# A fused Mamba, RWKV and mixture-of-experts kernel: sums ahead of jobs, a moved dt bank, B in two parts, and the norm shift on GpSimd

## The chip, the cores and the metric

The kernel runs on one core of a Trainium2 chip. The metric is the device time of one execution in microseconds, where lower is better. All arithmetic runs on the chip; the host only lays the weights out.

## The reference, cut to what matters

The program is a two-layer network on 4 sequences of 1024 tokens of width 128. The first layer (the long stage) is a macaron: half an RWKV channel mix, a Mamba block, half a channel mix again, with a layer norm ahead of each. Then come mixture-of-experts, attention and mixture-of-experts again, which the change doesn't touch. The Mamba block is

```python
xz = jnp.einsum('bld,ed->bel', hidden_states, W_in)        # x and z, 256 channels each
xc = gate[0] * silu(conv4(x)) + gate[1] * silu(conv4(x, dilation=2))
x_dbl = xT @ W_x.T                                         # dt_low (64), B (16), C (16)
delta = softplus(dt_low @ W_dt.T + b_dt)
def step(h, inp):                                          # 1024 steps, 256 x 16 states
    dA = exp(dlt_t[:, :, None] * A)
    h = h * dA + dlt_t[:, :, None] * B_t[:, None, :] * x_t[:, :, None]
    y_t = einsum('bdn,bn->bd', h, C_t)
y = (y + D_param * xT) * silu(z);  out = y @ W_out.T
```

## The kernel before, in words

The long stage is `macaron_phase`. Tokens are cut into 8 chunks of 512 (two per sequence). A chunk has 32 tiles: 2 blocks of 128 channels by 16 states. A tile i passes through all engines. TensorE (PE) spreads one row of B over 128 partitions into PSUM (`spread`, L1079). VectorE (DVE) multiplies it by u (`drive`, L863) and scans 512 steps (`scan`, L876). ScalarE (ACT) has made the decays four tiles ahead (`decays`, L626). GpSimd (POOL) multiplies the state by C (`read_state`, L459), which SP has broadcast from memory, and PE turns and sums the products in PSUM (`accumulate`, L1084). There are four state slots, four read slots and two drive banks.

Each engine runs one hand-written loop over all 256 tiles. In window w (the 32 tiles of chunk w) it slips in jobs at fixed tiles t: those of chunk m = w + 1 (convolution, z, low, B and C, dt, softplus), of chunk c = w + 2 (first norm and channel mix, second norm) and of chunk p = w - 1 (output projection, second half of the channel mix). An engine works its list strictly in order, so a job that waits holds up everything behind it. In PE's loop, tile i issues `spread(i + 1)`, then the jobs of t, then `sums(i)`, which accumulates tile i - 2.

A norm is `stats` on DVE, `root` on ACT (a Sqrt with a table of its own), `scale` on DVE (reciprocal L822, then the shift -mean / std, L824), `normalise` on ACT (four activations, L519), `turn_norm` on PE (four transposes, L997), and a copy on ACT. B and C come out of one product with three copies of their weights (L1061) and are kept as three bfloat16 parts: ACT makes a high part (L582), DVE a remainder (`bc_first`, L847 and L848), ACT the middle part (L591), DVE the last (`bc_second`, L855); spread multiplies all three by a bfloat16 pick of 96 rows. dt of block 0 goes to bank 0 and of block 1 to bank 1, where B and C stand too, so `project_dt(m, 1)` at t = 20 waits until DVE has read them:

```python
def project_dt(m, blk):
    pe.wait_ge(low_copied, m + 1)
    if blk == 1:
        pe.wait_ge(c_copied, m + 1)
        pe.wait_ge(bc_rest_ready, m + 1)
```

Ahead of the loop, ACT takes the roots of chunks 1 to 7 before it normalises chunk 0 for the second time, and both blocks of chunk 0 go through softplus before tile 0.

## Time and profile before

| | us |
|---|---|
| median of 3 runs (2123.09 to 2130.71) | 2126.76 |
| the profiled execution | 2128.19 |
| its span, first to last instruction | 2126.5 |
| long stage: first scan starts, last scan starts | 83.19, 743.49 |
| DVE, PE, ACT, POOL busy over the whole span | 1383.4, 1685.3, 1031.5, 798.1 |

The stage of the change is the first third of the span. In a row of a timeline the first number is the start, the second the duration, both in us, and the bracket tells how long the engine had been idle and who released it. PE rows give modelled ends. One and the same matmul takes about 0.39 us at the higher level of TensorE's clock (2.4 GHz) and 0.63 us at the lower one (1.2 GHz).

### The profile page before, as it was taken

To read this page: it belongs to the slowest core of one execution; us is meant where nothing else is said; L and a number is where in the kernel's file an instruction comes from. 1 tells how busy PE (TensorE), PEld (TensorE's weight loads), DVE (VectorE), ACT (ScalarE), POOL (GpSimd) and SP (SyncE) were. 2 spreads that over 40 slices of the span, in tenths; PEclk is the share of its full clock that TensorE was granted. 3 is DMA by queue.
4 is the path that set the end of the run, shared out by engine and by line. 5 is a ranking of instruction groups with operands and counts; after the bars stand their busy time and mean duration, and the time that the engine had idled before them with its cause. 6 is when DMAs were issued, how large, how long until landed. Compare 5 with 4: busy or idle time off the path is not lost. (4 is left out here: it accounts for less than half of the span.)

```text
span 2126.5 us, 38904 instructions
## 1 busy us (share of the span) xinstructions
PE 1685.3 (79%) x11130; PEld 1418.6 (67%) x11131; DVE 1383.4 (65%) x2988; ACT 1031.5 (49%) x2235; POOL 798.1 (38%) x834
## 2 busy tenths in 40 slices
PE   4678778687686653988369999999999999729883
PEld 3446556466464442877259999889999899628772
DVE  3488888888898917333447677677776776573334
ACT  3776767767765421555234344333343433315551
POOL 0466657657576504777210010010001000047773
PEclk8878798798886665999769999999999999759997
DMA  2133333333243330111300000000000000101115
GB/s 75 59 100 111 99 96 115 89 105 111 89 123 107 109 134 9 50 48 47 95 0 1 0 0 0 0 0 0 0 0 0 0 0 0 40 9 48 48 49 134
DMA packets 83024, 111.69 MB, mean 53 GB/s; under 512 B 11546, under 2 KB 44766, under 8 KB 82432
## 3 DMA queue, kind: packets, MB, share of 16 engines
q1 hardware_dynamic: 71920, 91.00, 14.1%
q0 software_dynamic: 9216, 17.85, 3.1%
q10 hardware_dynamic: 1808, 1.90, 0.3%
q8 instruction: 35, 0.57, 0.1%
q14 instruction: 45, 0.37, 0.1%
HBM read 95.76 MB, written 15.99 MB: 53 GB/s over the span
## 5 line engine op out<-in xcount | busy, mean ns | idle before, releaser
L459 POOL TENSOR_TENSOR taps_in<-mac_state,mac_c_all 128x512 f32<-128x512 f32 x256 | 328.1, 1284 | 154.4 <-DVE mac_state L876 100.7
L1930 ACT ACTIVATE attn_probs<-attn_ps_s,attn_neg_max 128x128 f32<-128x128 f32 (+7 forms) x258 | 190.8, 740 | 368.7 <-DVE attn_neg_max L1968 283.1
L1853 PE MATMUL attn_ps_o<-attn_v,attn_pT 128*128 x2304 | 303.3, 277 | 2.3 <-issue 1.4
L1853 PEld LDWEIGHTS attn_ps_o<-attn_v,attn_pT 128*128 128x128 f32 x2304 | 277.5, 192 | 7.8 <-issue 5.8
L1827 PE MATMUL attn_ps_s<-attn_xk,attn_y 128*128 (+1 forms) x1158 | 267.9, 358 | 1.1 <-ACT attn_probs L1930 1.1
L1968 DVE TENSOR_REDUCE attn_neg_max<-attn_ps_s 128x1 f32<-128x128 f32 (+7 forms) x258 | 194.1, 752 | 73.1 <-PE attn_ps_s L1829 70.6
L626 ACT ACTIVATE mac_decay<-mac_delta,neg_a 128x512 f32<-128x512 f32 x256 | 178.3, 715 | 91.4 <-DVE mac_state L876 87.8
L1777 POOL CAST attn_m<-attn_m_all 128x256 fp32r (+1 forms) x33 | 13.2, 402 | 547.6 <-PE attn_ps_p L1797 545.4
L1598 ACT ACTIVATE experts_hT<-experts_ps_h,experts_b 128x128 f32<-128x128 f32 x576 | 164.6, 369 | 104.5 <-PE experts_ps_h L1565 104.5
L863 DVE TENSOR_TENSOR mac_bank<-mac_u,mac_bank 128x512 f32<-128x512 f32 x256 | 174.4, 681 | 59.6 <-PE mac_bank L1079 57.3
L1827 PEld LDWEIGHTS attn_ps_s<-attn_xk,attn_y 128*128 128x128 f32 x1158 | 195.5, 191 | 26.4 <-issue 1.3
L1079 PE MATMUL mac_bank<-mac_bc,mac_pick 96*128 96x512 bf16 x256 | 115.9, 453 | 110.7 <-DVE mac_state L876 106.1
L1084 PE MATMUL mac_bank<-ident,taps_in 128*128 128x128 f32 x1024 | 187.3, 322 | 20.1 <-POOL taps_in L459 20.1
L2005 DVE COPY attn_pT<-attn_ps_t 128x512 f32<-128x512 f32 (+3 forms) x384 | 198.3, 544 | 2.7
L1084 PEld LDWEIGHTS mac_bank<-ident,taps_in 128*128 128x128 f32 x1024 | 153.8, 170 | 55.7 <-POOL taps_in L459 33.1
L876 DVE TENSOR_TENSOR_SCAN mac_state<-mac_decay,mac_carry,mac_bank 128x512 f32<-128x512 f32 x128 | 163.8, 1280 | 11.9 <-issue 0.4
L1841 PE MATMUL attn_ps_t<-ident,attn_probs 128*128 128x128 f32 x1152 | 169.9, 275 | 0.0
L1537 POOL DMA_INDIRECT expert_rows<-experts_ys,target x144 | 150.3, 1044 | 51.1 <-issue 39.9
L1575 PE MATMUL experts_ps_y<-w,experts_hT 128*128 x1152 | 166.1, 288 | 1.0 <-ACT experts_hT L1598 0.9
L1565 PE MATMUL experts_ps_h<-experts_xT,experts_w 128*128 128x128 f32 x1152 | 165.2, 288 | 0.3 <-issue 0.3
L876 DVE TENSOR_TENSOR_SCAN mac_state<-mac_decay,mac_bank 128x512 f32<-128x512 f32 x128 | 156.2, 1220 | 13.4 <-ACT mac_decay L626 2.1
L1525 POOL DMA_INDIRECT experts_xs<-token_rows,source x144 | 140.6, 977 | 54.2 <-issue 36.6
(252 smaller groups left out, 2936.7 us busy)
## 6 DMA issues: line engine op xcount, KB each, us to landing
mac_c_all<-c_rows SPq DMA_DIRECT2D x256, 256.0 KB, 3.2
combine_rows<-expert_rows SPq DMA_DIRECT2D x32, 256.0 KB, 5.2
w<-in_w SPq DMA_DIRECT2D x2, 2048.0 KB, 10.0
experts_xs<-token_rows,source POOLq DMA_INDIRECT x144, 2.5
expert_rows<-experts_ys,target POOLq DMA_INDIRECT x144, 2.3
x<-in_hidden SPq DMA_DIRECT2D x8, 256.0 KB, 8.2
token_rows<-mac_stage SPq DMA_DIRECT2D x8, 256.0 KB, 3.8
token_rows<-ln_stage SPq DMA_DIRECT2D x8, 256.0 KB, 2.7
```

What stands on the lines that cost most here:

```text
L459: pool.tensor_tensor(read[:, i % READS, :], state[:, i % STATES, :], c_all[:, i % CSLOTS, :], ALU.mult)\
L626: act.activation(decay[:, i % DECAYS, :], delta[:, q % 2, blk, :], ACT.Exp, scale=g.neg_a[:, blk, n:n + 1]).then_inc(decay_ready, 1)
L863: dve.tensor_tensor(bank[:, BANK_DRIVE + i % 2, :], u[:, q % 2, blk, :], bank[:, BANK_DRIVE + i % 2, :], ALU.mult).then_inc(driven, 1)
L876: dve.tensor_tensor_scan(state[:, i % STATES, :], decay[:, i % DECAYS, :], bank[:, BANK_DRIVE + i % 2, :], initial, ALU.mult, ALU.add).the ...
L1084: last = pe.matmul(bank[:, BANK_Y, j * P:(j + 1) * P], source[:, j * P:(j + 1) * P], ident[:, :], start=(first and j == 0), stop=final, is ...
L1575: last = pe.matmul(ps_y[:, m, 0:D], hT[:, m, c, :], g.w2[:, bass.ds(e * F + c * D, D)], start=(c == 0), stop=(c == FC - 1))
L1827: pe.matmul(ps_s[:, i % 2, lo:wide], y[:, slot, one, i * P:(i + 1) * P], xk[:, b % 2, two, lo:wide], start=(k == 0), stop=(hi < n and k == 2))
L1841: last = pe.transpose(ps_t[:, u % 2, (j - lo) * P:(j - lo + 1) * P], probs[:, s % 2, j * P:(j + 1) * P], g.ident[:, :])
L1853: last = pe.matmul(ps_o[:, 0:D], pT[:, s % 2, j * P:(j + 1) * P], v[:, G % 2, j, (s // TB) * D:(s // TB + 1) * D], start=(j == 0), stop=(j ...
L1930: act.activation(probs[:, s % 2, 0:n], ps_s[:, s % 2, 0:n], ACT.Exp, bias=neg_max[:, s % 2:s % 2 + 1], accum_out=row_sum[:, s % 4:s % 4 + ...
L1968: dve.tensor_reduce(neg_max[:, s % 2:s % 2 + 1], ps_s[:, s % 2, 0:(s % TB + 1) * P], AX.X, ALU.max, negate=True).then_inc(max_ready, 1)
L2005: dve.tensor_copy(pT[:, s % 2, lo * P:hi * P], ps_t[:, u % 2, 0:(hi - lo) * P])\
```

## The change

1. PE's loop issues `sums(i)` right behind `spread(i + 1)` and ahead of the jobs, and the catch-up behind a block's first tiles is cut in two (tiles 3 and 4 instead of three sums at tile 4).
2. dt of block 1 goes to bank 7 (the z bank); its wait on DVE is replaced by one on `zs_ready`.
3. B and C are kept as two float32r parts: one ACT copy, one DVE subtraction. `bc_first`, `bc_second` and `split_bc_rest` go. The pick is float32r, 64 rows.
4. The shift moves from DVE to GpSimd as two instructions (`make_shift`), at t = 15 and 26.
5. Ahead of the loop, chunk 0 is taken through its norm and convolution before ACT takes the root for chunks 1 to 7. Only block 0 passes softplus before tile 0; block 1, the z activations and the norm of chunk 2 follow in window 0, whose other jobs come two tiles later. A Sqrt on a spare tile and an earlier place of the first statistics precede the first norm; seven weight loads move from ACT's queue to SP's, behind two of the eight input loads.
6. Some jobs of chunk p come earlier (gate_z at t = 1, back-turn at 3, projection at 5, sum at 7).

```diff
+            def make_shift(k, c):                       # on GpSimd
+                pool.wait_ge(rstd_ready[k], c + 1)
+                pool.tensor_tensor(shift[k][:, :], mv[k][:, :, 0], rstd[k][:, :], ALU.mult).then_inc(shift_steps[k], 1)
+                pool.wait_ge(shift_steps[k], c + 1)
+                pool.tensor_scalar(shift[k][:, :], shift[k][:, :], -1.0, None, ALU.mult).then_inc(norm_ready[k], 1)
...
             for i in range(TILES):                      # on GpSimd
                 read_state(i)
...
-                    if t == 26:
+                    if t == 25 + late:
                         make_delta(m, 0)
-                    if t == 28:
+                    if t == 29 + late:
                         make_delta(m, 1)
+                if p >= 0:
+                    if t == 15:
+                        make_shift(2, p)
+                    if t == 26:
+                        make_shift(3, p)
+                if c < CHUNKS:
+                    if t == 26 + late // 2:
+                        make_shift(1, c)
...
             def split_bc(m):                            # on ACT
                 act.wait_ge(bc_summed, m + 1)
-                act.wait_ge(bc_ready, m)
-                act.activation(bc_hi[:, :], bank[0:3 * BC, 1, :], ACT.Copy).then_inc(bc_split, 1)
                 if m >= 2:
                     act.wait_ge(b_spread, PER * (m - 1))
-                act.activation(bc[0:BC, m % 2, :], bank[0:BC, 1, :], ACT.Copy)
+                act.activation(bc[:, m % 2, :], bank[0:2 * BC, 1, :], ACT.Copy).then_inc(bc_split, 1)
...
-            def split_bc_rest(m):
-                act.wait_ge(bc_rest_ready, m + 1)
-                act.activation(bc_mid[2 * BC:3 * BC, :], bc_rest[2 * BC:3 * BC, :], ACT.Copy).then_inc(bc_low_split, 1)
-                act.activation(bc[BC:2 * BC, m % 2, :], bc_rest[BC:2 * BC, :], ACT.Copy).then_inc(bc_low_split, 1)
...
             act.wait_ge(halo_zero, 1)                   # ACT ahead of the loop
             split(0)
+            root(0, 1)
             normalise(0, 1)
...
             softplus_exp(0, 0)
             softplus_excess(0, 0)
-            split_bc_rest(0)
-            softplus_exp(0, 1)
-            softplus_excess(0, 1)
-            for blk in range(NB):
-                softplus_ln(0, blk)
+            softplus_ln(0, 0)
             root(1, 1)
-            normalise(1, 1)
             act.wait_ge(neg_a_ready, 1)
             for i in range(AHEAD):
                 decays(i)
+            skip_term(0)
+            normalise(1, 1)
             copy_turned(1, 1)
             split(1)
...
+                if w == 0:                              # in ACT's loop
+                    if t == 1:
+                        softplus_exp(0, 1)
+                        softplus_excess(0, 1)
+                    if t == 2:
+                        normalise(0, 2)
+                    if t == 3:
+                        softplus_ln(0, 1)
+                    if t == 5:
+                        silu_z(0, 0, BANK_POST)
+                        silu_z(0, 1, BANK_Z)
...
-                dve.wait_ge(rstd_ready[k], c + 1)       # DVE, scale
-                dve.scalar_tensor_tensor(out=shift[k][:, :], in0=mv[k][:, :, 0], scalar=-1.0, in1=rstd[k][:, :],
-                                         op0=ALU.mult, op1=ALU.mult).then_inc(norm_ready[k], 1)
...
-            def bc_first(m):
-            def bc_second(m):
+            def bc_low(m):
                 dve.wait_ge(bc_split, m + 1)
+                dve.tensor_tensor(bc[BC:2 * BC, m % 2, :], bank[BC:2 * BC, 1, :],
+                                  bc[BC:2 * BC, m % 2, :].bitcast(F32), ALU.subtract).then_inc(bc_ready, 1)
...
             def project_dt(m, blk):                     # on PE
                 pe.wait_ge(low_copied, m + 1)
-                if blk == 1:
-                    pe.wait_ge(c_copied, m + 1)
-                    pe.wait_ge(bc_rest_ready, m + 1)
-                pe.matmul(bank[:, blk, :], g.w_dt[:, blk * P:(blk + 1) * P], low[:, :],
+                if blk == 1 and m > 0:
+                    pe.wait_ge(zs_ready, 2 * m + 2)
+                pe.matmul(bank[:, BANK_Z * blk, :], g.w_dt[:, blk * P:(blk + 1) * P], low[:, :],
...
-                if n == 4:                              # sums, on PE
-                    for k in range(i - 4, i - 1):
-                        accumulate(k)
-                elif n not in (2, 3) and i >= LAG:
+                if n == 3:
+                    accumulate(i - 3)
+                elif n == 4:
+                    accumulate(i - 3)
+                    accumulate(i - 2)
+                elif n != 2 and i >= LAG:
                     accumulate(i - LAG)
...
                 if i + 1 < TILES:
                     spread(i + 1)
+                sums(i)
+                late = 2 if w == 0 else 0
...
                 if t == 24:
                     turn_back(2 * w, BANK_Z)
-                sums(i)
```

## Rows read from the trace of the kernel before

**Rows 1.** Groups of VectorE instructions, 83 to 750 us: count, busy, mean, idle.
```profile
L863 DVE TENSOR_TENSOR mac_bank<-mac_u,mac_bank 128x512 f32<-128x512 f32 x255 | 173.7, 681 | 58.2 <-PE mac_bank L1079 57.3
L876 DVE TENSOR_TENSOR_SCAN mac_state<-mac_decay,mac_carry,mac_bank 128x512 f32<-128x512 f32 x128 | 163.8, 1280 | 11.9 <-issue 0.4
L876 DVE TENSOR_TENSOR_SCAN mac_state<-mac_decay,mac_bank 128x512 f32<-128x512 f32 x128 | 156.2, 1220 | 13.4 <-ACT mac_decay L626 2.1
L824 DVE SCALAR_TENSOR_TENSOR mac_shift<-mac_mv,mac_rstd 128x4 f32<-128x4 f32 x20 | 16.7, 837 | 0.7
L855 DVE TENSOR_TENSOR mac_bc<-mac_bc_rest,mac_bc_mid 32x512 bf16<-32x512 f32 x7 | 4.8, 683 | 0.2
```

**Rows 2.** Waits of VectorE, 83 to 750 us: total, times, longest.
```profile
DVE mac_bank L863 <- PE mac_bank L1079: 57.3, 39, 4.2
```

**Rows 3.** Timeline ahead of the loop and at its first tiles.
```profile
28.16 0.16 DVE L824 SCALAR_TENSOR_TENSOR mac_shift<-mac_mv,mac_rstd 128x4 f32<-128x4 f32 x1
...
37.23 0.32 ACT L507 ACTIVATE mac_std<-mac_mv,mac_eps 128x28 f32<-128x28 f32 x1 [9.97 <-DVE mac_mv L796]
37.45 1.63 ACT L519 ACTIVATE mac_stage<-x,mac_shift,mac_rstd 128x128 f32<-128x128 f32 x4
...
41.65 2.08 PE L1034 MATMUL mac_bank<-mac_xn,mac_taps_hi 128*128 128x512 f32 x4 [1.40 <-ACT mac_xn L551]
...
71.69 0.69 ACT L598 ACTIVATE mac_ex<-mac_bank,b_dt 128x512 f32<-128x512 f32 x1
...
83.19 1.22 DVE L876 TENSOR_TENSOR_SCAN mac_state<-mac_decay,mac_bank 128x512 f32<-128x512 f32 x1 [1.63 <-ACT mac_decay L626]
...
90.43 0.70 DVE L863 TENSOR_TENSOR mac_bank<-mac_u,mac_bank 128x512 f32<-128x512 f32 x1 [4.11 <-PE mac_bank L1079]
...
98.82 1.28 ACT L626 ACT_TABLE_LOAD   x1
```

**Rows 4.** Timeline where chunk 1 begins, its tiles 0 and 2.
```profile
161.55 0.68 DVE L863 TENSOR_TENSOR mac_bank<-mac_u,mac_bank 128x512 f32<-128x512 f32 x1
...
163.82 1.12 PE L1084 MATMUL mac_bank<-ident,taps_in 128*128 128x128 f32 x4 [2.39 <-POOL taps_in L459]
...
169.76 0.69 DVE L863 TENSOR_TENSOR mac_bank<-mac_u,mac_bank 128x512 f32<-128x512 f32 x1 [2.30 <-PE mac_bank L1079]
```

**Rows 5.** Timeline of the dt job of chunk 1's window.
```profile
218.09 2.04 PE L1070 MATMUL mac_bank<-mac_low,w_dt 64*128 64x512 f32 x2 [3.67 <-DVE mac_bc_rest L848]
...
224.12 0.70 DVE L863 TENSOR_TENSOR mac_bank<-mac_u,mac_bank 128x512 f32<-128x512 f32 x1 [4.08 <-PE mac_bank L1079]
```

**Rows 6.** Timeline of the two norms late in the same window.
```profile
239.41 3.18 ACT L519 ACTIVATE mac_stage<-x,mac_shift,mac_rstd 128x128 f32<-128x128 f32 x8 [0.22 <-DVE mac_shift L824]
...
243.03 1.91 PE L997 MATMUL mac_bank<-ident,mac_stage 128*128 128x128 f32 x8
...
246.41 0.67 DVE L863 TENSOR_TENSOR mac_bank<-mac_u,mac_bank 128x512 f32<-128x512 f32 x1
```

**Rows 7.** Timeline, the last scan.
```profile
743.49 1.28 DVE L876 TENSOR_TENSOR_SCAN mac_state<-mac_decay,mac_carry,mac_bank 128x512 f32<-128x512 f32 x1
```

**Rows 8.** Three products' lines: count, duration in ns min/median/max, first and last start.
```profile
L1079 PEld LDWEIGHTS mac_bank<-mac_bc,mac_pick x256: 95/98/152, 72.5 to 740.9; 96*128 96x128 bf16 x128
L1079 PE MATMUL mac_bank<-mac_bc,mac_pick x256: 376/389/634, 72.5 to 740.9; 96*128 96x512 bf16 x128
...
L1034 PEld LDWEIGHTS mac_bank<-mac_xn,mac_taps_hi x256: 186/188/337, 41.7 to 614.7; 128*128 128x128 f32 x128
L1034 PE MATMUL mac_bank<-mac_xn,mac_taps_hi x256: 387/397/988, 41.7 to 614.9; 128*128 128x512 f32 x128
...
L1070 PE MATMUL mac_bank<-mac_low,w_dt x32: 589/693/1190, 64.7 to 641.4; 64*128 64x512 f32 x32
```

**Rows 9.** Groups of GpSimd instructions over the whole span: busy, mean.
```profile
L455 POOL COPY mac_carry<-mac_state 128x1 f32<-128x1 f32 x128 | 25.9, 203 | 82.0 <-DVE mac_state L876 81.5 <-PE mac_bank L1084 0.2
...
L436 POOL TENSOR_TENSOR mac_low_bits<-mac_ln,mac_low_bits 128x512 f32<-128x512 f32 x16 | 20.4, 1272 | 0.7 <-ACT mac_ln L618 0.7
```

More of the change, by code:

```diff
@@ L242, in macaron_phase @@
         eps = s_.sb("eps", [P, 1])
+        spare = s_.sb("spare", [P, 1])
         fa = [s_.sb(f"fa{f}", [P, 1 + L]) for f in range(2)]
@@ L308, in macaron_phase @@
         rstd_ready = [s_.sem(f"rstd_ready{k}") for k in range(4)]
+        shift_steps = [s_.sem(f"shift_steps{k}") for k in range(4)]
         norm_ready = [s_.sem(f"norm_ready{k}") for k in range(4)]
@@ L398, in keep_rows @@
                              stage[3][:, :, :]).then_inc(rows_kept, 16)
-            for c in range(CHUNKS):
+            load_x(0)
+            load_x(1)
+            for dst, name in g.rest_weights:
+                sp.dma_start(dst, A[name]).then_inc(w_rest_in, 16)
+            for c in range(2, CHUNKS):
                 load_x(c)
@@ L468, in _ @@
                 pool.memset(fa[f][:, 0:1], 0.0).then_inc(made, 1)
-            pool.memset(pick[:, :], 0.0).then_inc(pick_steps, 1)
-            for part in range(3):
+            pool.memset(pick_full[:, :], 0.0).then_inc(pick_steps, 1)
+            for part in range(2):
                 pool.wait_ge(pick_steps, 1 + part)
-                pool.affine_select(out=pick[:, :], in_=pick[:, :], compare_op=ALU.not_equal, fill=1.0,
+                pool.affine_select(out=pick_full[:, :], in_=pick_full[:, :], compare_op=ALU.not_equal, fill=1.0,
                                    base=-BC * part, pattern=[[-1, BC]], channel_multiplier=1).then_inc(pick_steps, 1)
+            make_shift(1, 0)
             rest(0)
-            for blk in range(NB):
-                low_part(0, blk)
-            for blk in range(NB):
-                make_delta(0, blk)
-                make_u(0, blk)
+            low_part(0, 0)
+            make_delta(0, 0)
+            make_u(0, 0)
+            make_shift(1, 1)
             rest(1)
@@ L570, in silu_z @@
                     act.wait_ge(gated_ready, 2 * (m - 2) + blk + 1)
-                act.activation(zsT[:, m % 2, blk, :, :].rearrange("p j c -> p (j c)"), bank[:, BANK_Z, :], ACT.Silu)\
+                act.activation(zsT[:, m % 2, blk, :, :].rearrange("p j c -> p (j c)"), bank[:, at, :], ACT.Silu)\
                     .then_inc(zs_ready, 1)
@@ L597, in softplus_exp @@
                 act.wait_ge(delta_ready, 2 * m)
-                act.activation(ex[:, blk, :], bank[:, blk, :], ACT.Abs, bias=g.b_dt[:, blk:blk + 1])\
+                act.activation(ex[:, blk, :], bank[:, BANK_Z * blk, :], ACT.Abs, bias=g.b_dt[:, blk:blk + 1])\
                     .then_inc(mag_ready, 1)
@@ L601, in softplus_exp @@
                     act.wait_ge(u_ready, 2 * (m - 1))
-                act.activation(delta[:, m % 2, blk, :], bank[:, blk, :], ACT.Relu, bias=g.b_dt[:, blk:blk + 1])\
+                act.activation(delta[:, m % 2, blk, :], bank[:, BANK_Z * blk, :], ACT.Relu, bias=g.b_dt[:, blk:blk + 1])\
                     .then_inc(ramp_ready, 1)
@@ L645, in _ @@
                 act.dma_start(dst, A[name]).then_inc(w_conv_in, 16)
-            for dst, name in g.rest_weights:
-                act.dma_start(dst, A[name]).then_inc(w_rest_in, 16)
             act.wait_ge(made, 3)
+            act.activation(spare[:, :], eps[:, :], ACT.Sqrt)
             root(0, 0)
@@ L651, in _ @@
             copy_turned(0, 0)
+            for blk in range(NB):
+                act.wait_ge(taps_made, blk + 1)
+                act.activation(taps[0][:, blk, :, :].rearrange("p k c -> p (k c)"), g.taps_in[:, blk, :],
+                               ACT.Copy).then_inc(taps_hi, 1)
             relu(0, 0)
@@ L658, in _ @@
             act.activation(neg_a[:, :, :], g.a_log[:, :, :], ACT.Exp).then_inc(gate_exp, 1)
-            for blk in range(NB):
-                act.wait_ge(taps_made, blk + 1)
-                act.activation(taps[0][:, blk, :, :].rearrange("p k c -> p (k c)"), g.taps_in[:, blk, :],
-                               ACT.Copy).then_inc(taps_hi, 1)
+            act.wait_ge(pick_steps, 3)
+            act.activation(pick[:, :], pick_full[:, :], ACT.Copy).then_inc(pick_steps, 1)
             root(1, 0)
-            root(0, 1)
             normalise(1, 0)
@@ L748, in _ @@
                         softplus_exp(m, 1)
[L749 to L752 removed]
+                    if t == 22 + late:
+                        softplus_excess(m, 1)
+                    if t == 24 + late:
                         softplus_ln(m, 0)
                         softplus_ln(m, 1)
[L755 to L758 removed]
```

306 lines of the change are left out of this document (148 added, 158 removed).

## The prediction

> **What bounds the kernel now.** The page's chain of waits reaches back only to the last stage, so I went by stage: first the busy time by slices, to find the long stage; then the groups of VectorE's instructions in it [rows 1]. A tile is one drive and one scan: 0.68 + 1.28 = 1.96 us where the state is carried over, 0.68 + 1.22 = 1.90 where it isn't. 256 tiles make 494 us of the 661.6 between the first scan's start and the last one's end (83.19 to 744.77) [rows 3, 7]. The rest is what VectorE does for other chunks, and its waits. Next the waits of VectorE [rows 2]: all but some 7 us are for one thing, the spread product, 57.3 us in 39 waits. The reader is to see that VectorE is the bound of this stage, that only PE ever makes it wait, and that each microsecond off VectorE's own list counts fully as long as PE's list keeps up. Then the timeline tells where the waits lie. Seven of eight chunks have one of 4.1 to 4.2 us ahead of tile 22, as in [rows 5]: PE stands at dt of block 1, which waits for VectorE's second remainder, with the sums behind it; GpSimd's read slots then stay full. After it come 0.4 to 0.8 us at tile 23. The others are at the chunk's start (0.5 to 2.3 us at tiles 1 and 2 [rows 4]), with a few of 0.2 to 1.1. Last the stretch ahead of the loop [rows 3]: ACT waits 9.97 us for the statistics of seven chunks that nobody needs yet.
>
> **Ahead of the loop.** Chunk 0's second shift was ready at 28.3, and from its normalising to the convolution is 4.2 us (37.45 to 41.65) [rows 3]. With the root of chunks 1 to 7 out of the way the convolution would start at 28.3 + 0.4 (hop over GpSimd) + 4.2 = 32.9. The earlier first norm and the hidden Sqrt table (1.28) give perhaps 2 more: 31.0, so 10.6 earlier. Bounds: 8.5 if none of the 2 comes, 12 if the input loads that are now behind the weights let the taps land earlier. From there to tile 0, ACT's list loses ten activations of about 0.65 (five of softplus of block 1, one Ln, two of the B split, two z activations; 0.69 in [rows 3]) = 6.5, and one normalising with its wait, 1.63 + 0.6: 8.7. Scan 0 starts at 83.19 - 10.6 - 8.7 = 63.9. Then PE holds the spread of tile 1 behind the turn of chunk 1, whose normalising now follows four decays and the skip term: about 5 us after scan 0's start drive 1 begins, at 68.9, and drive 2 at 70.8 (before 90.43, after the wait of 4.11 that goes away with it [rows 3]).
>
> **Chunk 0.** From drive 2 to the next chunk's first drive were 161.55 - 90.43 = 71.1 [rows 3, 4]. Off go two B instructions (1.4), one shift (0.8) and the wait at tile 22 (4.2). On come what was postponed. The z projection of chunk 1 now waits on PE for both z activations of chunk 0; ACT reaches them at t = 5, behind softplus of block 1, a normalising and three table loads of 1.28 [rows 3]: I make it 3.5 late (0 to 6). And the shift at t = 27 stands behind GpSimd's two delta instructions: 2.2 by the reasoning below (0 to 4). 71.1 - 6.4 + 5.7 = 70.4, so chunk 1 starts at 141.2, 20.4 earlier.
>
> **VectorE's own list, chunks 1 to 7** (583.2 us, 161.55 to 744.77 [rows 4, 7]). B in two parts takes 2 of 3 instructions of 0.68 in six windows: 8.2. The shift goes 19 more times at a mean of 0.84: 15.9 [rows 1]; it is 0.16 with GpSimd at rest [rows 3], so nearly all of it is waiting for a GpSimd instruction of 1.27 to end. What is left in its place on VectorE has a PSUM operand or one input, and those rows don't stretch. Cost on VectorE: nothing new.
>
> **The waits, chunks 1 to 7** (47.7 of the 57.3). The wait at tile 22, with that at 23, goes: the z activation it now waits for was done eight tiles ago, and sums stand ahead of the job. Six windows of 4.2 + 0.6 = 29. What is late next? Two things. (a) The chunk's start stays: PE has just done little, its product takes 0.63 instead of 0.39 [rows 8], and the first part of the convolution plus one turn lies between two spreads as before. The part that was GpSimd's lateness (2.39 on PE [rows 4]) gets smaller, but tile 3 now carries two sums, convolution and back-turn, and the projection comes at 5 instead of 8. I take 3.2 a chunk, against 2.8 on average now (1 to 5). (b) The new one. The two norms at t = 26: before, ACT began normalising 1.4 us after scan 26 ended and PE was through 0.8 before drive 30 needed its spread [rows 6]. Now GpSimd comes to the shifts only after read 25, two delta instructions, read 26: 0.05 + 1.27 + 2.6 + 1.27 = 5.2 after scan 25, plus four small instructions at 0.2 with their waits (copy 0.20 [rows 9]), 1.0: that is 4.3 us after scan 26. Behind it on ACT: two normalisings, 3.2 [rows 6]; behind these on PE: the second turn, then spread 30, 1.9 at the lower clock. Spread lands at 9.5, while VectorE is there at 0.4 + 3 x 1.96 = 6.3: a new wait of 3.2 to 3.7 ahead of tile 30, in five windows (0 if GpSimd's small instructions overtake nothing and ACT has slack, 6 if the decays behind the normalisings run dry too); 0.8 in window 6. So 5 x 6.6 + 4.0 + 1.5 = 38.5, 9.2 less than before.
>
> By the Trainium skill, "TensorE: Matmul & The Clock Gate", section "Weight-path perf modes — Fast Weight Load (FWL) and DoubleRow", weights that aren't fp32 load fast and fp32 ones don't, which speaks against item 3. The rows agree as far as they go: 98 ns for the bfloat16 pick, 188 ns for float32r taps [rows 8]. All on the path, 0.09 x 256 would add 23 us and give 2098; but the load lies under the product before it wherever PE is busy, and where PE is idle VectorE isn't waiting for it. My sum takes none.
>
> **The sum.** Last scan's end: 141.2 + 583.2 - 8.2 - 15.9 - 9.2 = 691.1, before 744.8: 53.7 less. Two norms in the tail take a hop over GpSimd, 0.45 each on the path: 52.8 less. The profiled execution took 2128.2 (span 2126.5, median 2126.8, 1.4 under it): 2075.4; I say 2075. Nothing behind the stage is touched.
>
> **The rivals.** (A) The shift's detour is hidden, at t = 26 and 27: then 17 + 0.8 + 2.2 = 20 more come off, 2055. For: ACT's list at t = 27 needs only its decays, four tiles ahead. Against: PE's order, in which the turn stands ahead of spread 30 with 0.8 to spare. (B) PE becomes the bound at the chunk starts: sums plus convolution plus spread fill a tile at the higher clock level, and each job moved to tiles 3 to 8 is in front of a spread. Then some 2.5 more in each of 7 chunks, and only 14 instead of 20 at the start: 17 + 6 = 23, 2098. (C) The dt bank doesn't help, as the activations of the B split or the low part hold PE at the same tile: 29 + 4 don't come, 2108. Against: ACT's list loses three activations there, and the wait's releaser was VectorE. (D) Slower: float32r operands with the picked row broadcast are worked like plain float32. A float32 product is two records of 0.69 in place of one of 0.39 [rows 8], some 0.69 more per spread; PE's tile with jobs is full, so it counts in about 20 tiles of 7 chunks, 97 us: 2170. It decides as soon as PE's tile is longer than 1.96. Against: the convolution has float32r operands and one record of 0.397 [rows 8].
>
> **How the numbers follow.** Forecast 0.50 (2063 to 2087), A 0.22, B 0.17, C 0.05, D 0.05, no effect 0.01. The range holds the first three with the bounds of the start (8.5 to 12, 0 to 6): 2050 to 2100. A measurement of this kernel tells 0.3% (6 us) from no change; only D is slower: faster 0.93, same 0.02, slower 0.05.
>
> **What would show it.** Right: first scan near 64, no wait of over 1 us ahead of tile 22, one of about 3.5 ahead of tile 30 with PE's turn ahead of it, no mac_shift line on VectorE, chunk lengths of 78 to 80. Wrong: PE as releaser at more than 4 tiles a chunk (B), spread product over 0.45 at the higher clock (D), ACT's decays as releaser of scans in chunk 0, or GpSimd's shift instructions taking a microsecond each.

## The result, and the profile after

The changed kernel takes 2102.55 us (median of 4 runs, 2100.87 to 2103.07), the one before 2127.18 beside it. The ratio is 0.9884, 95% interval 0.9865 to 0.9902: 24.6 us faster, some 21 to 29. Forecast were 52 us and 2075, range 2050 to 2100. The span goes from 2126.5 to 2099.1.

From the first part of the profile's page: VectorE's busy time falls by 28.1 us, as wished; PE's rises by 65.4.

```profile
PE 1750.7 (83%) x11130; PEld 1416.6 (67%) x11131; DVE 1355.3 (65%) x2948; ACT 1022.4 (49%) x2217; POOL 804.3 (38%) x881
```

The timeline at the stage's start, where chunk 1 begins, and the last scan (start, duration, both in us); they answer to [rows 3, 4, 7].

```profile
27.43 2.08 PE L1040 MATMUL mac_bank<-mac_xn,mac_taps_hi 128*128 128x512 f32 x4 [1.41 <-ACT mac_xn L578]
...
62.41 1.22 DVE L884 TENSOR_TENSOR_SCAN mac_state<-mac_decay,mac_bank 128x512 f32<-128x512 f32 x1
```

```profile
143.13 0.67 DVE L871 TENSOR_TENSOR mac_bank<-mac_u,mac_bank 128x512 f32<-128x512 f32 x1
```

```profile
716.04 1.28 DVE L884 TENSOR_TENSOR_SCAN mac_state<-mac_decay,mac_carry,mac_bank 128x512 f32<-128x512 f32 x1
```

The convolution starts at 27.43 (before 41.65), the first scan at 62.41 (forecast 63.9), chunk 1 at 143.13 (forecast 141.2). The last scan ends at 717.32, where the forecast had 691.1.

Waits of VectorE from 60 to 730 us (total, times, longest), to [rows 2].

```profile
DVE mac_bank L871 <- PE mac_bank L1087: 52.0, 48, 4.6
DVE mac_gated L893 <- PE mac_bank L1092: 27.2, 14, 3.2
```

The drives wait for the spread product 52.0 us in 48 waits, not 57.3 in 39. The second row is new: VectorE's gate `gate_z`, at t = 1 and 17 of each window, waits for the last sums of a block. 2.5 of its 27.2 us lie behind the last scan; the other 24.7 stand in no term of the forecast.

The norms' shift on GpSimd, groups from 60 to 730 us, beside the 16.7 us that it took on VectorE [rows 1].

```profile
L450 POOL TENSOR_SCALAR mac_shift<-mac_shift 128x4 f32<-128x4 f32 x22 | 4.9, 222 | 1.9
L448 POOL TENSOR_TENSOR mac_shift<-mac_mv,mac_rstd 128x4 f32<-128x4 f32 x22 | 4.4, 198 | 9.2 <-DVE mac_rstd L841 9.2
```

Chunk lengths, from one chunk's first drive to the next one's, are 84.1, 84.0, 83.3, 84.0, 83.3 and 82.9 for chunks 1 to 6 (before 88.8, 83.3, 87.3, 83.4, 87.3, 79.1; forecast 78 to 80). Here is the end of chunk 1's window, where the two norms of t = 26 go through; it answers to [rows 6].

```profile
221.40 1.11 PE L1003 MATMUL mac_bank<-ident,mac_stage 128*128 128x128 f32 x4 [0.42 <-ACT mac_stage L546]
...
222.44 0.79 PE L1087 MATMUL mac_bank<-mac_bc,mac_pick 64*128 64x512 f32 x1
...
223.16 1.11 PE L1092 MATMUL mac_bank<-ident,taps_in 128*128 128x128 f32 x4
...
223.27 0.70 DVE L871 TENSOR_TENSOR mac_bank<-mac_u,mac_bank 128x512 f32<-128x512 f32 x1 [3.29 <-PE mac_bank L1087]
...
224.21 0.79 PE L1087 MATMUL mac_bank<-mac_bc,mac_pick 64*128 64x512 f32 x1
...
224.93 0.71 PEld L1092 LDWEIGHTS mac_bank<-ident,taps_in 128*128 128x128 f32 x4 [0.44 <-issue]
224.93 1.11 PE L1092 MATMUL mac_bank<-ident,taps_in 128*128 128x128 f32 x4
```

That is the new wait that the forecast put ahead of tile 30, in size (3.29; 3.26 to 3.76 in chunks 1 to 5, 1.79 in chunk 6; forecast 3.2 to 3.7 and 0.8) and in place: two turns ahead of the spread. What follows was not forecast. PE goes back to back, spread 0.79 and sums 1.11, one pair in 1.77 us, and VectorE needs 1.96: PE regains 0.2 us a tile. Then the convolution comes, and at the gate PE is still behind:

```profile
229.23 2.05 PE L1040 MATMUL mac_bank<-mac_xn,mac_taps_hi 128*128 128x512 f32 x4
...
233.59 0.66 PE L1092 MATMUL mac_bank<-ident,taps_in 128*128 128x128 f32 x4
...
234.29 0.69 DVE L893 TENSOR_TENSOR mac_gated<-mac_bank,mac_zsT 128x512 f32<-128x512 f32 x1 [3.18 <-PE mac_bank L1092]
```

The same stretch in windows: length, then busy time of PE, PEld, DVE, ACT and POOL with their instructions, the granted clock, the share of DMA and GB/s.

```profile
211.00:220.00 9.00, 6.66 (x20) 3.68 (x21) 8.63 (x11) 4.64 (x10) 8.05 (x11) 0.50 0.29 87
220.00:229.00 9.00, 8.57 (x27) 5.10 (x28) 5.46 (x6) 8.15 (x17) 8.92 (x8) 0.50 0.36 109
229.00:238.00 9.00, 9.00 (x32) 6.04 (x30) 5.54 (x8) 2.65 (x4) 5.14 (x8) 0.75 0.45 125
```

PE is busy all of the 9 us from 229 on, and the granted clock is 0.50, the lower level (1.2 GHz), until past 229: PE had been busy 6.66 of 9 us before, waiting for the two normalisings.

The spread product by its line (count, duration in ns min/median/max), to [rows 8]:

```profile
L1087 PEld LDWEIGHTS mac_bank<-mac_bc,mac_pick x256: 182/182/334, 52.5 to 713.9; 64*128 64x128 f32 x128
L1087 PE MATMUL mac_bank<-mac_bc,mac_pick x256: 490/498/1411, 52.6 to 713.9; 64*128 64x512 f32 x128
```

The product of float32r operands takes 498 ns where the bfloat16 one took 389, and its weights 182 where they took 98; its mean over the 256 went from 453 to 604, which is 39 of PE's 65 us.

### The profile page after: what moved, and what is told of

It is laid out like the page before. It is cut to its first block and busy times, and to the rows that moved or that the text cites. A ratio compares the mean times of both kernels' runs of the same rounds, so it can differ in the third digit from the quotient of the medians.

```text
span 2099.1 us, 38888 instructions
## 1 busy us (share of the span) xinstructions
PE 1750.7 (83%) x11130; PEld 1416.6 (67%) x11131; DVE 1355.3 (65%) x2948; ACT 1022.4 (49%) x2217; POOL 804.3 (38%) x881
## 5 line engine op out<-in xcount | busy, mean ns | idle before, releaser
L1092 PE MATMUL mac_bank<-ident,taps_in 128*128 128x128 f32 x1024 | 201.0, 332 | 4.4 <-POOL taps_in L468 4.4
L1087 PE MATMUL mac_bank<-mac_bc,mac_pick 64*128 64x512 f32 x256 | 154.4, 604 | 51.7 <-DVE mac_state L884 49.6
L1092 PEld LDWEIGHTS mac_bank<-ident,taps_in 128*128 128x128 f32 x1024 | 133.5, 165 | 77.1 <-issue 57.9
```

The lines of the kernel that those rows point to most:

```text
L1092: last = pe.matmul(bank[:, BANK_Y, j * P:(j + 1) * P], source[:, j * P:(j + 1) * P], ident[:, :], start=(first and j == 0), stop=final, is ...
```

## The experiments

Before the first run there were two theories. P: PE's own list is the bound at the chunk starts, and the float32r spread makes it too long; a wait taken away in one place comes back in another. G: the gate's new place, two tiles earlier, is the cause, and its waits go when it goes back. Each ratio below is to the kernel before, run beside it on the same chip, with its 95% interval.

**The gate one tile later.**

```diff
-                if t == 1 and p >= 0:
+                if t == 2 and p >= 0:
...
-                if t == 17:
+                if t == 18:
```

> The changed kernel with the two gate products one tile later on VectorE (tiles 2 and 18 in place of 1 and 17), nothing else. Theory G (the step that failed is the gate product's place: it now stands ahead of the sum it needs, and VectorE was otherwise free): each of the 14 waits of 0.7 to 3.2 us loses up to one tile of 1.96, 27.2 us of waits become some 5, and the time falls by about 20 to 2082 us. Theory P (PE's list is what is late at these tiles, the gate product only stands first in line): the wait moves to the drive of the next tile, releaser the spread product; the time falls by less than 8, to 2095 or more.

2096.19 us, 0.9868 (0.9852 to 0.9885), an interval that overlaps the change's. Waits of VectorE in it:

```profile
DVE mac_bank L871 <- PE mac_bank L1087: 73.3, 59, 4.5
```

The gate no longer waits but for 2.5 us behind the last scan, and the drives wait 73.3 us instead of 52.0. The sum falls from 79.2 to 75.8. G falls; the gate was the place where PE's lateness was met.

**The operands of the spread.** First two bfloat16 parts in place of two float32r parts, which keeps fewer bits of B and C, then item 3 undone (three bfloat16 parts again). The first changes the operands' type alone, with 64 rows as in the change; the second also brings back the 96 rows. Both edits are shown in part.

```diff
-        bc = s_.sb("bc", [2 * BC, 2, CH], F32R)
+        bc = s_.sb("bc", [2 * BC, 2, CH], BF16)
...
-        pick = s_.sb("pick", [2 * BC, BC], F32R)
+        pick = s_.sb("pick", [2 * BC, BC], BF16)
```

> The changed kernel with B and C kept as two bfloat16 parts and a bfloat16 pick (B and C then lose low bits, so the output is slightly coarser); everything else as changed. The spread product is 498 ns now against 389 before, its weight load 182 against 98. Theory P: PE's list is full at tiles 0 to 14, so 0.1 to 0.2 us less per spread counts at some 15 tiles in 8 chunks: 12 to 24 us less, 2079 to 2091, and the waits for the spread at tiles 5, 6, 7 and 14 vanish. Theory G: the spread is hidden but for those short waits: under 8 us, 2095 or more.

```diff
+                act.activation(bc_hi[:, :], bank[0:3 * BC, 1, :], ACT.Copy).then_inc(bc_split, 1)
...
+            def split_bc_rest(m):
...
+            def bc_second(m):
...
-                pe.matmul(bank[:, BANK_DRIVE + i % 2, :], pick[:, n:n + 1].to_broadcast([2 * BC, P]),
+                pe.matmul(bank[:, BANK_DRIVE + i % 2, :], pick[:, n:n + 1].to_broadcast([3 * BC, P]),
```

> The changed kernel with item 3 alone undone: B and C as three bfloat16 parts with the bfloat16 pick, two more instructions on VectorE in a chunk and three on ScalarE. The forecast priced item 3 at -8.2 us (VectorE's list) and nothing on PE: then this is 8 us slower than the changed kernel, 2107. With PE as the bound (two bfloat16 parts were 11 us faster than two float32r parts), the two nearly cancel: 2096, between 2090 and 2100.

2087.42 us, 0.9826 (0.981 to 0.9843), and 2084.35 us, 0.9798 (0.9779 to 0.9817). The first is where theory P had it, though the waits at tiles 5 to 7 didn't vanish (7.4 us in chunks 1 to 6, 9.7 in the change). The second is some 6 us under the lower end of what was expected. The product of two bfloat16 parts, and PE where the norms have gone through:

```profile
L1087 PEld LDWEIGHTS mac_bank<-mac_bc,mac_pick x256: 91/93/143, 52.4 to 699.0; 64*128 64x128 bf16 x128
L1087 PE MATMUL mac_bank<-mac_bc,mac_pick x256: 375/388/632, 52.9 to 699.0; 64*128 64x512 bf16 x128
```

```profile
219.01 0.60 PE L1087 MATMUL mac_bank<-mac_bc,mac_pick 64*128 64x512 bf16 x1
219.54 0.72 PEld L1092 LDWEIGHTS mac_bank<-ident,taps_in 128*128 128x128 f32 x4 [0.43 <-issue]
219.54 1.12 PE L1092 MATMUL mac_bank<-ident,taps_in 128*128 128x128 f32 x4
...
220.59 0.61 PE L1087 MATMUL mac_bank<-mac_bc,mac_pick 64*128 64x512 bf16 x1
```

Waits and PE's timeline of the kernel with three parts, at the same place as above:

```profile
DVE mac_bank L893 <- PE mac_bank L1112: 34.4, 22, 4.3
...
DVE mac_gated L915 <- PE mac_bank L1117: 12.6, 11, 2.4
```

```profile
224.54 1.11 PE L1028 MATMUL mac_bank<-ident,mac_stage 128*128 128x128 f32 x4 [0.43 <-ACT mac_stage L551]
...
225.44 0.63 PE L1112 MATMUL mac_bank<-mac_bc,mac_pick 96*128 96x512 bf16 x1
225.44 0.23 PEld L1117 LDWEIGHTS mac_bank<-ident,taps_in 128*128 128x128 f32 x1
225.87 1.01 PE L1117 MATMUL mac_bank<-ident,taps_in 128*128 128x128 f32 x4
...
226.71 0.38 PE L1112 MATMUL mac_bank<-mac_bc,mac_pick 96*128 96x512 bf16 x1
...
228.33 0.38 PE L1112 MATMUL mac_bank<-mac_bc,mac_pick 96*128 96x512 bf16 x1 [0.79 <-DVE mac_state L906]
```

Here, too, two turns make PE late. But from the start of the spread to that of the sums is 0.43 us (225.44 to 225.87), where the changed kernel has 0.72 (222.44 to 223.16), and the next spread starts 1.27 behind the first, not 1.77. Part of the second figure is the clock: it is granted at 0.89 from 226 to 229 here, where the changed kernel has 0.50. Two tiles later PE is idle for 0.79: it has caught up before the convolution comes. The gate waits 12.6 us in place of 27.2. From chunk 1 to the last scan, all waits of VectorE for PE, summed over the timeline, fall from 65.5 to 39.8 us, while its busy time rises by 9.2 (1355.3 to 1364.5). So item 3, forecast as a gain of 8.2 us, costs 18 (0.9884 against 0.9798).

The type is not all of it. Here is the time from a spread's start to that of the sums behind it, as the median over the spreads whose sums follow without a wait (67 of 256 before, some 215 in the others):

| kernel | spread | higher clock, us | lower clock, us |
|---|---|---|---|
| before; item 3 undone | 96 rows, bfloat16 | 0.22 | 0.40 |
| two bfloat16 parts | 64 rows, bfloat16 | 0.32 | 0.54 |
| the change | 64 rows, float32r | 0.43 | 0.72 |

With 96 rows the weight load of the sums starts together with the spread, 0.43 us ahead of the sums (225.44 to 225.87); with 64 rows of either type it starts only when the sums do (219.54, 224.93), and the spread's own load is no longer ahead of the spread either. So going from three parts to two cost PE 0.10 to 0.14 us a spread, and float32r another 0.11 to 0.18. In time the type alone is worth 12 us (0.9884 against 0.9826); the other 6, with some 9 us more work on VectorE in that kernel, go with the rows, though the two runs' intervals touch. Why 64 rows hide no load isn't shown, and no run has a float32r spread of 96 rows.

**Is it the picked row's broadcast?** The pick is written out at its full width of 128 columns, float32r as before.

```diff
-        pick = s_.sb("pick", [2 * BC, BC], F32R)
+        pick = s_.sb("pick", [2 * BC, NS, P], F32R)
...
-                pe.matmul(bank[:, BANK_DRIVE + i % 2, :], pick[:, n:n + 1].to_broadcast([2 * BC, P]),
+                pe.matmul(bank[:, BANK_DRIVE + i % 2, :], pick[:, n, :],
```

> The changed kernel with the float32r pick written out at full width (16 tables of 64x128) in place of one column broadcast 128 times; ScalarE writes it once ahead of the loop (3 to 4 us there). The spread's record is 498 ns with a weight load of 182, the convolution's, also float32r but with plain weights, 397 with a load of 188. Theory B (the broadcast column makes the float32r spread slow): the record falls to 390 to 400 and the time by 8 to 10 on the whole. Theory L (what is slow is the load of 4-byte weights ahead of a single product): both durations stay, and the time is the same or up to 4 higher.

```profile
L1087 PE MATMUL mac_bank<-mac_bc,mac_pick x256: 491/498/1412, 52.6 to 714.0; 64*128 64x512 f32 x128
```

The same durations (the weight load's median is 183), the same 0.43 and 0.72 us up to the sums, and 2100.74 us, 0.9878 (0.9847 to 0.991). The broadcast isn't the cause.

**PE's clock.** Three products that nobody reads, in tiles 29 to 31, so that PE is busier while the norms go through.

```diff
+                if m < CHUNKS and t in (29, 30, 31):
+                    pe.wait_ge(ramp_ready, 2 * m + 1)
+                    for k in range(3):
+                        pe.matmul(bank[:, 0, :], taps[0][:, 0, k, :], taps[1][:, 0, 0:4, :].rearrange("p k c -> p (k c)"), start=True, stop=True)
```

> The changed kernel with three spare float32r products of 512 columns at each of tiles 29, 30 and 31, into bank 0, which nobody reads then (work added, nothing left out). TensorE's granted clock is at the lower level from tile 22 to tile 2 of the next chunk (0.50 in the changed kernel at 211 to 232 us). If the activity brings the higher level before the convolution starts, the gate product's wait at tile 1 (0.7 to 3.2 us in seven chunks, 16 in all) shrinks and the time falls by 5 to 12. If it doesn't, PE's list only gets 1.5 us a tile longer at the lower level and the time rises by 10 to 20.

```profile
229.00:238.00 9.00, 9.00 (x43) 6.09 (x42) 7.72 (x9) 3.73 (x7) 6.64 (x10) 1.00 0.55 139
```

```profile
DVE mac_bank L871 <- PE mac_bank L1087: 61.2, 60, 4.5
DVE mac_gated L893 <- PE mac_bank L1092: 16.7, 13, 2.1
```

The clock is granted in full from 229 on, where the change had 0.75 over those 9 us. The gate waits less (16.7), the drives more (61.2). In all 2102.52 us, 0.9874 (0.9854 to 0.9895): no difference, and neither of the two outcomes expected. What the higher clock gave back, the added products took: the drives wait 5.5 us at tile 31 and 3.8 at tile 0, where the change, from chunk 1 on, has no such waits. So the clock by itself stays unpriced.

**Item 1 undone, item 4 undone, item 2 undone.**

```diff
-                sums(i)                             # behind spread(i + 1)
+                sums(i)                             # behind the jobs of t
```

> The changed kernel with the sums behind the jobs again on PE, as before the change. Theory G: the gate product's sum comes later still, by the jobs of tiles 1 and 17 (a convolution part of 1.5, a turn of 0.6), so its waits grow by 1 to 2 us each: 15 to 25 us slower, 2118 to 2125. Theory P: PE does the same work in sum, so the total changes by less than 8 either way.

```diff
-                pool.tensor_tensor(shift[k][:, :], mv[k][:, :, 0], rstd[k][:, :], ALU.mult).then_inc(shift_steps[k], 1)
-                pool.tensor_scalar(shift[k][:, :], shift[k][:, :], -1.0, None, ALU.mult).then_inc(norm_ready[k], 1)
+                dve.scalar_tensor_tensor(out=shift[k][:, :], in0=mv[k][:, :, 0], scalar=-1.0, in1=rstd[k][:, :],
+                                         op0=ALU.mult, op1=ALU.mult).then_inc(norm_ready[k], 1)
```

> The changed kernel with the shift back on VectorE. My account: VectorE's list gets 19 to 20 instructions of 0.84 back, 16 us; the waits ahead of tile 30 (3.3 to 3.8 in five chunks, 1.8 in the sixth, 1.7 ahead of tile 31 in chunk 0) go, 21 us. Net -5 (2098), between -12 and +3. Rival (the detour over GpSimd costs nothing, the wait ahead of tile 30 comes from another thing): the wait stays and the time rises by 16, to 2119.

```diff
-                pe.matmul(bank[:, BANK_Z * blk, :], g.w_dt[:, blk * P:(blk + 1) * P], low[:, :],
+                    pe.wait_ge(c_copied, m + 1)
+                    pe.wait_ge(bc_ready, m + 1)
+                pe.matmul(bank[:, blk, :], g.w_dt[:, blk * P:(blk + 1) * P], low[:, :],
```

> The changed kernel with item 2 alone undone: dt of block 1 in bank 1 again, waiting for VectorE's subtraction of B. Alone in the kernel before, the z bank was worth 37 us. With the sums already ahead of the jobs and one subtraction in place of two, PE waits 0.7 instead of 3.7 at this tile and the sums aren't behind it: the loss should be 0 to 10 us (2098 to 2109). If the two items add up, it is 30 or more (2130).

Without the first half of item 1 (the catch-up stays cut in two): 2115.84 us, 0.9966 (0.9951 to 0.998), so it is worth 17 us in this company. Theory P as it was put for this run, under 8 us either way, missed, and the time is in G's range: the gate waits 36.8 us and the drives 57.9. The order of PE's list counts, then, and not only how much work is in it; that the gate's place isn't the cause stands by the first run. Without item 2: 2110.94 us, 0.9935 (0.9912 to 0.9957); item 2 is worth 11, just above the 0 to 10 expected. Without item 4: 2089.67 us, 0.9845 (0.9828 to 0.9861). The shift back on VectorE makes the kernel 8 us faster, though VectorE is busy 19 us more (1374.6 against 1355.3). Waits of VectorE in it:

```profile
DVE mac_bank L871 <- PE mac_bank L1087: 34.3, 47, 4.5
DVE mac_gated L893 <- PE mac_bank L1092: 20.1, 11, 3.5
```

The waits fall from 79.2 to 54.4 us, the one ahead of tile 30 to under 0.6. The detour over GpSimd took less from VectorE than it then made it wait for. The later waits don't come from the one ahead of tile 30: with it gone, the drives of tiles 5 to 7 in chunks 1 to 6 wait 9.7 us as before, and the gates at tile 1 13.8 in place of 16.7.

**The shift earlier.** `scale` at t = 25, and GpSimd's shifts ahead of its two delta instructions; first in the changed kernel, then with three parts; then items 3 and 4 both undone.

```diff
+                if t == 25 and p >= 0:
+                    make_shift(3, p)
+                if t == 25 + late // 2 and c < CHUNKS:
+                    make_shift(1, c)
```

> The changed kernel with the scale of the two late norms at tile 25 in place of 26, and GpSimd's shifts at tile 25, ahead of its two delta instructions instead of behind them. My account of the wait ahead of tile 30 (0.5 in GpSimd's list in front of the shift, not the shift itself): the norm is ready some 4 us earlier, the waits of 3.3 to 3.8 in five chunks, 1.8 in the sixth and 1.7 in chunk 0 go: 15 to 21 us less than the changed kernel, about 2078 to 2084 where it is 2099. Rival (PE at its lower clock is full from tile 24 on, so what goes at tile 30 comes back at tile 1): under 8 us less.

> Three bfloat16 parts (item 3 undone) together with the scale of the late norms at tile 25 and GpSimd's shifts ahead of its delta instructions. Item 3 undone alone gave a ratio of 0.9798, the earlier shift alone took 3 us off the changed kernel since PE stayed full at the lower clock. With PE's list lighter the wait ahead of tile 30 (2.6 to 3.1) should be worth more: 6 to 12 off the 2084 of the three parts, 2072 to 2078. If PE stays full: 2080 to 2084.

> Items 3 and 4 both undone: three bfloat16 parts and the shift on VectorE. The shift on VectorE was 8 us faster than on GpSimd where PE was full. If VectorE's 16 us are again covered by PE's waits: 2074 to 2080. If VectorE is the bound once PE's list is lighter: 2084 to 2092.

2099.05 us, 0.9869 (0.9852 to 0.9885): the wait ahead of tile 30 goes from some 3.5 to between 1.7 and 2.25, the kernel stays, as the rival had it. 2089.79 us, 0.9833 (0.9804 to 0.9863), and 2088.56 us, 0.983 (0.98 to 0.986): both a little slower than item 3 undone alone (0.9798), though the intervals touch. For the first, 6 to 12 us faster was expected; the second is where it was expected if VectorE was the bound. With three parts the detour over GpSimd looks worth some 7 us to the good, which the touching intervals don't settle; with float32r it is 8 to the bad.

**Item 2 alone, in the kernel before.**

> The kernel before with one item of the change, dt of block 1 in the z bank. The forecast priced the wait at tiles 22 and 23 at 29 us in six windows plus 4 in chunk 0: 2094. Rival: the dt product is only one of several things in PE's list there, and part of the wait moves to another place: 10 to 20 less, 2107 to 2117.

Here dt of block 1 goes to the z bank, and the waits that guard the two banks move with it. 2091.62 us, 0.9826 (0.9808 to 0.9844), 37 us faster: more than the whole change. VectorE's waits for the spread:

```profile
DVE mac_bank L863 <- PE mac_bank L1078: 23.4, 27, 4.1
```

They were 57.3. The waits at tile 22 are gone but for 0.8 us in two chunks, and nothing came in their place. The forecast's price for this step, 29 + 4, was right.

**Which item takes the rest?** With items 3 and 4 undone the kernel stood at 2088.6, though item 2 and the new start should give 2072 between them. Four kernels built up from the kernel before: items 2 and 5; 1, 2 and 5; 2, 5 and 6; and the change without 6. The edit of item 1 is the `sums` line above. That of item 6, undone in the last of them, holds more than item 6: it also puts the three sums back at tile 4 (the second half of item 1) and one channel-mix product, `ffn_k`, back at tile 5. From here on item 6 means all of this, and item 1 the place of `sums(i)` alone.

```diff
-                if t == 1 and p >= 0:
+                if t == 3 and p >= 0:
...
-                if t == 17:
+                if t == 19:
...
-                if n == 3:
-                    accumulate(i - 3)
-                elif n == 4:
-                    accumulate(i - 3)
-                    accumulate(i - 2)
-                elif n != 2 and i >= LAG:
+                if n == 4:
+                    for k in range(i - 4, i - 1):
+                        accumulate(k)
+                elif n not in (2, 3) and i >= LAG:
...
-                    if t == 3:
+                    if t == 5:
                         turn_back(2 * p + 1, BANK_POST)
```

> Only the z bank for dt's block 1 (item 2) and the new start of the stage (item 5) are kept; items 1, 3, 4 and 6 are as in the kernel before. Theory S (the two gains add, since in the kernel before with item 2 alone TensorE left only 23 us of drive waits in a stage): 2127 less 36 for the bank less 18 for the start, 2070 to 2076 us, a ratio near 0.974; the first drive near 62, the drive of chunk 1 near 143, tile 22 without a wait. Theory F (TensorE's own list has a floor: an earlier start is eaten by waits for the spread product in chunks 1 to 7): 2085 to 2092 us, the same as item 2 alone, with drive waits of about 40 us in place of 23.

> As the run before, with the sums of TensorE ahead of its jobs too (item 1), so without items 3, 4 and 6. It prices item 1 without the float32r parts. Theory S: the sum ahead of the jobs was worth 17 us where TensorE was at its end; with the three bfloat16 parts there is spare time on TensorE, so it is worth little: within 5 us of the run with items 2 and 5. Theory I (the place of the sum is itself a wait for VectorE's gate): 10 us or more faster than that run, 2060 us or less.

> Items 2, 5 and 6, with 1, 3 and 4 undone: beside the run with items 2 and 5 it prices item 6, beside the run with items 1, 2, 5 and 6 (2088.6 us) item 1. Theory S (item 6 costs by its waits): 10 to 18 us slower than the run with items 2 and 5, 2084 to 2092 us. Theory F: the same as that run within 4 us.

> The changed kernel with item 6 alone undone: the gate's input, the way back, the projection and the sum of chunk p at the places of the kernel before. Theory S (the earlier places bring the gate waits of 27 us and the long chunks): 2090 us or less, with gate waits below 10 us. Theory F (TensorE's list is full whichever order it has): 2098 to 2106 us, and the waits that leave the gate come back at the drives.

| kept | median us | ratio, 95% interval |
|---|---|---|
| 2 | 2091.62 | 0.9826 (0.9808 to 0.9844) |
| 2, 5 | 2072.3 | 0.9742 (0.9712 to 0.9771) |
| 2, 5, 6 | 2079.88 | 0.9778 (0.9754 to 0.9802) |
| 1, 2, 5 | 2093.61 | 0.9836 (0.9811 to 0.9861) |
| 1, 2, 5, 6 | 2088.56 | 0.983 (0.98 to 0.986) |
| 1, 2, 4, 5, 6 | 2084.35 | 0.9798 (0.9779 to 0.9817) |
| 1, 2, 3, 4, 5 | 2107.37 | 0.9915 (0.9886 to 0.9944) |
| all six | 2102.55 | 0.9884 (0.9865 to 0.9902) |

Items 2 and 5 are the whole gain, 55 us, and their kernel is the best of all. The floor that its rival foresaw isn't there. Its waits of VectorE:

```profile
DVE mac_bank L893 <- PE mac_bank L1112: 23.2, 22, 4.3
```

Only 2.5 us at the gate, 23.2 at the drives as with item 2 alone. Adding item 1 costs 20 us, where it was expected to cost 5 at most or to gain 10. It puts 16.7 us of waits where there were hardly any, at the channel mix of tile 23 (L862 on VectorE, which waits for PE's `ffn_v`), and 7 more at the drives:

```profile
DVE mac_bank L893 <- PE mac_bank L1112: 30.2, 25, 4.3
DVE mac_bank L862 <- PE mac_bank L1053: 17.2, 6, 3.5
```

```profile
314.11 1.11 PE L1117 MATMUL mac_bank<-ident,taps_in 128*128 128x128 f32 x4 [1.35 <-POOL taps_in L470]
...
314.87 2.05 PE L1065 MATMUL mac_bank<-mac_xn,mac_taps_hi 128*128 128x512 f32 x4
...
319.10 0.70 DVE L893 TENSOR_TENSOR mac_bank<-mac_u,mac_bank 128x512 f32<-128x512 f32 x1 [2.86 <-PE mac_bank L1112]
...
364.90 2.74 PE L1117 MATMUL mac_bank<-ident,taps_in 128*128 128x128 f32 x12
...
367.57 1.12 PE L1103 MATMUL mac_bank<-mac_low,w_dt 64*128 64x512 f32 x2
...
368.73 0.69 ACT L627 ACTIVATE mac_ex<-mac_bank,b_dt 128x512 f32<-128x512 f32 x1 [4.60 <-PE mac_bank L1103]
...
374.90 2.04 PE L1053 MATMUL mac_bank<-w_ffn,mac_kact 128*128 128x128 f32 x8 [2.99 <-ACT mac_th L572]
...
377.05 0.70 DVE L862 SCALAR_TENSOR_TENSOR mac_bank<-mac_th,mac_bank 128x512 f32<-128x512 f32 x1 [3.48 <-PE mac_bank L1053]
```

The sums stand ahead of the jobs now, and the rows show two places. At tile 0 they wait 1.35 us for GpSimd's read, and the convolution stands behind them. At tile 20 it is their length: three sums in one go (2.74 us) stand ahead of the second dt product, ACT waits 4.60 us for it, where it waits 1.95 without item 1, PE then waits 2.99 for ACT's tanh, and VectorE 3.48 for `ffn_v`. This kernel has the three sums in one piece; in the change they are cut in two. Item 6 looks to cost 8 us beside items 2 and 5, a little under the 10 to 18 expected by one theory and over the 4 by the other; beside items 1 to 5 it looks to bring 7. The intervals overlap both times. With item 6 undone the gate's waits are met at the drives, as theory F had it (74.8 us in 69 waits, 2.5 at the gate).

## Why the prediction missed, point by point

**Right.** VectorE as the bound of the kernel before and PE as the releaser of nearly all its waits. The new start: 18.4 us at chunk 1's first drive against 20.4 forecast, and 18 us in time (0.9742 against 0.9826). Some of that is luck: the convolution came 14.2 us earlier, outside the bounds of 8.5 to 12, and between the first scan and chunk 1 the changed kernel lost 3.4 us on the forecast. The z bank: 37 us alone for a forecast of 33. The wait at tile 22 gone, the new wait ahead of tile 30 in size and place, the shift gone from VectorE, nothing changed behind the stage.

**Wrong, first: "the load lies under the product before it wherever PE is busy, and where PE is idle VectorE isn't waiting for it. My sum takes none."** The load lay under its neighbours in the kernel before, with 96 rows; with 64 rows it lies under nothing. The product itself was held to cost no more than before on the strength of the convolution's 397 ns [rows 8]. That row is a median over products of 128 rows, most with others of their kind ahead of them. The spread, with 64 rows and between turns, takes 498 ns, and at the lower clock level 0.79 us in place of 0.63; no run tells which of the two differences does it. Where PE was behind, each spread cost 0.29 to 0.32 us more up to the sums at the lower level, a bit under half of it by the rows and the rest by the type. This is the step that cost most: item 3 was to bring 8.2 us and took 18; this is 26 of the 28 us missed. With item 3 undone the same forecast would have read 2083.6; measured were 2084.35. That is the total only, and in part luck: some 10 us of gate waits and 6.6 at the channel mix were in no term there either, and the drives waited less than forecast.

By the Trainium skill, "TensorE: Matmul & The Clock Gate", section "Weight-path perf modes — Fast Weight Load (FWL) and DoubleRow", the fast load brings nothing for fp32 weights. The rows here, 182 ns for float32r and 93 to 98 for bfloat16, go with that. The prediction had worked the slower load out as 23 us more, all on the path, and 2098, and left it out of the sum.

**Wrong, second: the waits of VectorE by drives alone.** The sum had no term for the gate, which moved from t = 3 to t = 1 with item 6 and was costed at nothing. From chunk 1 on the forecast had 38.5 us of waits, measured were 38.9 at the drives and 24.7 at the gate. With the start's 1.9 that is 27 us, and the last scan ended 26 later than forecast. For the most part these are the same microseconds as under the first point, counted where VectorE stood waiting for them: with item 3 undone all its waits for PE, gate and drives and channel mix, are 25.7 us less. Undoing item 6 shows that its place was no cause: the same lateness of PE is then met at drives. The step that failed here is that "each microsecond off VectorE's own list counts fully as long as PE's list keeps up" was used as if PE kept up. Rival B, at 0.17, had PE as the bound and 2098 for it, but 6 of B's us were a weaker start that didn't come (14 against the 18.4 measured), and it had nothing of item 3. Of the signs of being wrong, B's came (PE as releaser at 8 of chunk 1's tiles, not 4) and so did D's, a spread product over 0.45 us at the higher clock, though not as two records and not at 2170; GpSimd's shift instructions took 0.2 us each.

**Wrong, third: item by item prices.** Items 1, 4 and 6 have no price of their own. Item 1 is worth 17 us beside the float32r spread and costs 11 to 20 with three bfloat16 parts. Item 4 costs 8 beside the float32r spread. The rest is within overlapping intervals: item 4 brings 7 with three parts; item 6 brings 7 in the change, nothing beside items 1, 2 and 5, and costs 8 beside items 2 and 5. The sum gave items 1 and 6 nothing. Of item 4 it made a cost of 5: 15.9 off VectorE, 17.8 on as waits ahead of tile 30, 2.2 in chunk 0, 0.9 in the tail. That came out at 8 in the change, and perhaps as a gain once the spread was short.

**The range** took 2100 as its upper end from B's 2098. B alone as worked out reached no further, as it had PE late at seven chunk starts and not at tiles 14 and 17 too, and priced no spread that takes longer.

## What to carry to other kernels

Before something is taken off the bounding engine and put on the engine that feeds it, compare the two engines' time per tile in the stretches where the feeder catches up: 1.96 against 1.77 us is slack of a tenth, and 3.3 us of lateness would need 17 such tiles to be made up. Price every consumer of the feeder (here drives and gate), not the one that waits today. Price a change of an operand's type or rows by the time from its start to the next instruction's start, between its real neighbours, and look in the trace whether the weight loads still start ahead. When a change has several items, time its surest ones alone first: two of six gave 55 us here, and the other four took 30 back.

## What the runs showed of the hardware

A product of 64 x 512 float32r operands between transposes of 128 rows has a record of 498 ns (median of 256), with or without a broadcast pick, the same product of bfloat16 operands 388; the weight loads are 182 and 93 ns. At the lower clock level a float32r spread and its four turns took 1.77 us, back to back, and a bfloat16 one of 64 rows 1.58 (219.01 to 220.59).

A bfloat16 product of 96 rows has the same record as one of 64 (389 and 388 ns), but the transposes of 128 rows start 0.22 us behind it (0.40 at the lower clock), and 0.32 (0.54) behind the one of 64. In the first case their weight load starts with the product, in the second only with the transposes.

An instruction of 128 x 4 with two SBUF inputs is 0.17 us on VectorE, or as long as GpSimd's instruction beside it. From the kernel with items 2 and 5, two shifts and GpSimd's delta:

```profile
216.48 0.17 DVE L854 SCALAR_TENSOR_TENSOR mac_shift<-mac_mv,mac_rstd 128x4 f32<-128x4 f32 x1
...
216.71 1.27 POOL L448 TENSOR_TENSOR mac_delta<-mac_delta,mac_low_bits 128x512 f32<-128x512 f32 x1
216.77 1.23 DVE L854 SCALAR_TENSOR_TENSOR mac_shift<-mac_mv,mac_rstd 128x4 f32<-128x4 f32 x1
```

The first shift ends before the GpSimd instruction starts; the second starts 0.06 us into it and takes 1.23, up to its end. By the Trainium skill, "SBUF — State Buffer", section "SBUF: two separate sides", the pair of ports that both engines share is held for a whole instruction; the trace agrees.
